# Attention: value products in two steps of each group of four, two quarters of the keys each

### What is the reference?

```python
# layer 0 (causal), B = 16, S = 512, H = 16, head width 16
scores = jnp.einsum('bhqd,bhkd->bhqk', q, k) * scale
scores = jnp.where(causal, scores, jnp.finfo(jnp.float32).min)
ex = jnp.exp(scores - jnp.max(scores, axis=-1, keepdims=True))
attn = ex / (jnp.sum(ex, axis=-1, keepdims=True) + 1e-08)
o = jnp.einsum('bhqk,bhkd->bhqd', attn, v)          # the value products
out = jnp.einsum('bsi,oi->bso', o, w_out) + b_out
x = _layernorm(x + out)
...
# layer 1: keys and values shared by all heads
scores = jnp.einsum('bhqd,bkd->bhqk', q, k) * scale
out = jnp.einsum('bhqk,bkd->bhqd', jax.nn.softmax(scores, axis=-1), v)
```

### Which lines change?

The value products of a group are made at `j == 1` (quarters 0 and 1 of the keys) and at `j == 2` (quarters 2 and 3) in place of one quarter at each of the four steps. The waits for exponentials, masks, values and the emptied bank stand at `j == 1`, and the signal that the products are done comes at `j == 2`.

```diff
+    SUMS_AT = (1, 2)
...
                             G = bp * GROUPS + gp
                             pp = par if bp is b else 1 - par
-                            if j == 0:
+                            if j not in SUMS_AT:
+                                return
+                            if j == SUMS_AT[0]:
 
                                 if causal:
                                     pe.wait_ge(masked, (bp * H) + gp * GH + GH)
...
                                 pe.wait_ge(v_evac, (bp + 1) * NV)
                                 at(pe, o_evac, G)
-                            kb = j
-                            q0 = kb * P if causal else 0
-                            c0 = start_of[kb]
-                            for hh in range(GH):
-                                head = gp * GH + hh if causal else 0
-                                mm = pe.matmul(o_ps[32 * hh:32 * hh + 32, 0, q0:S], vo[:, pp, kb, head, :],
-                                               probs[:, gp % 2, hh, c0:c0 + S - q0], start=kb == 0, stop=kb == TB - 1)
-                            if j == GH - 1:
+                            half = SUMS_AT.index(j) * (TB // 2)
+                            for kb in range(half, half + TB // 2):
+                                q0 = kb * P if causal else 0
+                                c0 = start_of[kb]
+                                for hh in range(GH):
+                                    head = gp * GH + hh if causal else 0
+                                    mm = pe.matmul(o_ps[32 * hh:32 * hh + 32, 0, q0:S], vo[:, pp, kb, head, :],
+                                                   probs[:, gp % 2, hh, c0:c0 + S - q0], start=kb == 0, stop=kb == TB - 1)
+                            if j == SUMS_AT[-1]:
                                 mm.then_inc(pv_done, 1)
```

### What does the profiler show before the change?

The page is one execution under the profiler, slowest core; times in us unless marked ns, Lnnn a source line. Parts: engine busy times, 40 slices in busy tenths (PEclk is TensorE's granted clock), DMA queues, the critical chain, the costliest instruction groups (busy, mean ns, idle before and its releaser), DMA issues. The chain is left out here.

```text
span 3640.0 us, 60278 instructions
## 1 busy us (share of the span) xinstructions
PE 2931.9 (81%) x19160; PEld 2160.6 (59%) x19160; DVE 2216.3 (61%) x5285; ACT 1827.4 (50%) x3453; POOL 1552.3 (43%) x1721
## 2 busy tenths in 40 slices
PE   5999999999965655299999417999999999996575
PEld 4667776777654544299999404445455445445564
DVE  4676766676743433444444456877877777873466
ACT  2555555555532222166666434666665665662154
POOL 5364645464436666388888530011111011013456
PEclk9999999999977777699999758999999999995589
DMA  4556565656425555488888873232332322213433
GB/s 102 112 114 117 120 109 112 117 117 112 92 83 175 169 170 172 123 142 145 146 143 144 203 246 69 66 69 53 76 65 53 76 64 53 71 38 125 148 101 93
DMA packets 296876, 410.20 MB, mean 113 GB/s; under 512 B 37246, under 2 KB 243583, under 8 KB 287360
## 3 DMA queue, kind: packets, MB, share of 16 engines
q1 hardware_dynamic: 238592, 317.44, 36.6%
q0 software_dynamic: 57984, 88.91, 12.1%
HBM read 214.31 MB, written 189.27 MB: 111 GB/s over the span
## 5 line engine op out<-in xcount | busy, mean ns | idle before, releaser
L480 ACT ACTIVATE l_probs<-l_ps_exp 128x512 f32<-128x512 f32 (+1 forms) x1792 | 952.3, 568 | 721.6 <-PE l_ps_exp L342 718.6
L319 PE MATMUL l_ps_max<-l_k_stack,l_q_stack 126*128 126x512 f32 (+3 forms) x2048 | 770.9, 396 | 77.9 <-DVE l_row_max L658 26.2
L658 DVE TENSOR_REDUCE l_row_max<-l_ps_max 128x1 f32<-128x512 f32 x1024 | 681.1, 686 | 226.2 <-PE l_ps_max L319 208.9
L342 PE MATMUL l_ps_exp<-l_q_stack,l_k_stack 128*128 128x512 f32 (+3 forms) x2048 | 694.8, 381 | 11.0 <-ACT l_probs L480 10.3
L319 PEld LDWEIGHTS l_ps_max<-l_k_stack,l_q_stack 126*128 126x128 f32 x2048 | 394.1, 193 | 290.0 <-DVE l_row_max L658 194.0
L366 PE MATMUL l_ps_o<-l_probs,l_v_ones 128*32 128x512 f32 (+3 forms) x4096 | 466.3, 528 | 21.3 <-POOL l_probs L707 11.8
L342 PEld LDWEIGHTS l_ps_exp<-l_q_stack,l_k_stack 128*128 128x128 f32 x2048 | 371.3, 192 | 109.9 <-ACT l_probs L480 43.7
L734 POOL TENSOR_TENSOR l_x_residual<-l_x_residual,l_b_out 128x1024 f32<-128x1024 f32 x32 | 76.3, 2384 | 701.0 <-DMA l_x_residual<-x 701.0
L707 POOL TENSOR_SCALAR_AFFINE_SELECT l_probs<-l_probs 128x384 f32<-128x384 f32 (+1 forms) x512 | 197.1, 410 | 332.7 <-ACT l_probs L480 332.7
L1752 POOL DMA_INDIRECT e_sorted_rows<-e_x_rows,e_positions x256 | 268.0, 1047 | 165.5 <-issue 141.9
L2067 POOL DMA_INDIRECT e_sum<-e_y_tile,e_x_tile x181 | 280.5, 1550 | 64.8 <-issue 50.9
(11 more groups left out here) (316 smaller groups left out, 6835.5 us busy)
## 6 DMA issues: line engine op xcount, KB each, us to landing
l_q_stack<-l_q_stacked SPq DMA_DIRECT2D x384, 128.0 KB, 4.3
e_x_tile<-e_sorted_rows SPq DMA_DIRECT2D x272, 138.0 KB
l_q_stacked<-l_q_parts SPq DMA_DIRECT2D x32, 1024.0 KB, 5.7
l_k_stack<-l_k_stacked SPq DMA_DIRECT2D x192, 128.0 KB, 5.5
l_x_to_turn<-x SPq DMA_DIRECT2D x32, 512.0 KB, 5.7
l_k_stacked<-l_k_parts SPq DMA_DIRECT2D x16, 1024.0 KB, 4.9
l_x_residual<-x SPq DMA_DIRECT2D x32, 512.0 KB, 5.7
x<-l_y_out SPq DMA_DIRECT2D x32, 512.0 KB, 4.6
```

What stands on the lines that cost most here:

```text
L319: mm = pe.matmul(m_ps[:, m_bank(part), col:col + w], qs[0:MAX_ROW, hm, qb * P:(qb + 1) * P], kr, start=True, stop=not causal)
L342: mm = pe.matmul(e_ps[:, e_bank(s, bk), col:col + w], kr, qs[:, s, q0:S], start=True, stop=True)
L480: act.activation(probs[:, g % 2, j, c * S:c * S + width[c]], e_ps[:, e_bank(s, c), 0:width[c]], ACT.Exp, scale=SCALE).then_inc(e_exped, 1)
L658: dve.tensor_reduce(col, m_ps[:, m_bank(part), :], AX.X, ALU.max).then_inc(m_reduced, 1)
```

### How fast was the old version?

| what | value |
| --- | --- |
| median of 3 runs | 3632.48 us (3630.81 to 3642.3) |
| the profiled execution: its own time, its span | 3641.8 us, 3640.0 us |
| layer 0 attention, 90 to 1170 us: TensorE / VectorE / ScalarE busy | 959.81 / 699.62 / 581.27 us of 1080 |
| layer 1 attention, 2240 to 3290 us: TensorE / VectorE / ScalarE busy | 984.95 / 816.30 / 644.19 us of 1050 |
| granted TensorE clock in these two stretches | 0.96 and 1.00 |
| layer 1, TensorE at the turn of x (L387) waiting for VectorE's `l_xT_lo` | 13.0 us, 14 times |
| layer 0, TensorE at the turn of x (L387) waiting for VectorE's `l_xT_lo` | 9.0 us, 13 times |
| layer 0, TensorE at the value products (L366) waiting for ScalarE's `l_o_raw` | 6.1 us, 14 times |

### What was predicted before the run?

TensorE was taken to bound both attention layers (busy 960 of 1080 us and 985 of 1050 us). The terms -27 - 14 - 10 + 15 + 19 gave -17 us, so 3615 us, between 3580 and 3655 us.

### Did it help?

New time over old: 1.0092, so slower.

| | before | after |
| --- | --- | --- |
| median | 3634.57 us (4 runs) | 3668.69 us (4 runs, 3664.56 to 3673.83) |
| ratio | 1 | 1.0092, 95% interval 1.007 to 1.0113 |
| profiled execution, span | 3640.0 us | 3667.2 us |
| mean granted TensorE clock | 0.908 | 0.897 |
| layer 0, first to last write of the normed output `l_y_out` | 189.0 to 1041.1: 852.1 us | 187.9 to 1053.5: 865.6 us |

The change made the kernel slower by 0.92%. In the two traces 13.5 us of the loss lie in layer 0 and 12.5 us in layer 1; nothing between them moved (the rest of the difference of 27.2 us between the spans lies ahead of and behind the two layers). The medians are 34.1 us apart: the profiled execution of the kernel before (3641.8 us) was slower than its median.

The account below looks back on a forecast made before the run.

Parts of the forecast that it names:

- Merging two blocks of products saves 0.15 us of fixed time each, 27 us in all: Both layers: a merged pair pays the fixed 0.15 us once; 38 us over 128 groups, of which 27 us counted.
- The waits for masks and for the emptied output bank vanish, 14 us: Group's first step: waits for masks (11.8 us) and `l_o_raw` (6.1 us) mostly vanish as products come later; 14 us saved.
- that at the turn of x, 10 us: Layer 1: the two turns of x move a block of products apart, hiding most of 13.0 us waiting for `l_xT_lo`; 10 us.
- In layer 0 the turn of x at step 8 waits about 1 us longer, 15 us in all: Layer 0, second turn of x: loses the 1.0 us block ahead, so its 0.69 us wait grows; 15 us over 15 bodies.
- In layer 1 three steps of scores in a row outrun VectorE by 0.3 us per group, 19 us in all: Layer 1: TensorE makes a step of scores in 2.49 us, VectorE needs 2.74 us; 19 us added over 64 groups.
- its two banks as slack: Layer 1, three steps of scores without products: VectorE has two banks of slack, within the 0.3 us per group estimate.
- TensorE bounds layer 1: Layer 1: TensorE taken as the bound, busy for 985 of 1050 us.
- The way to the other side: Merging saves nothing and layer 1's long stretches wait 1 us per group for VectorE: 3687 us, or 3655 if half do.

### Why was the prediction wrong?

I forecast 3615 us, 17 us faster. It came out at 3669 us, 34 us slower, outside the range of 3580 to 3655 us. Two things outweigh what the merging saves. In layer 0 one group's new order lengthens a wait from 0.69 to 1.76 us, and TensorE's clock then falls to 1.2 GHz in most bodies; with that one group changed the kernel took 29.1 us more. In layer 1 the new order makes TensorE wait for VectorE's row maxima; that layer's change alone cost 14.7 us, and turned into a gain of 22.4 us when the maxima were given half the work. The forecast's steps were these.

1. **Merging two blocks of products saves 0.15 us of fixed time each, 27 us in all.** Right. A merged block takes 1.85 us where two take 2.00 us, and the page's busy time of the products fell by 46.7 us. In layer 0 a body at full clock has 1.1 us less work for TensorE, about 15 us over the layer.

2. **The waits for masks and for the emptied output bank vanish, 14 us, and in layer 1 that at the turn of x, 10 us.** These waits did go: idle time ahead of the products fell from 21.3 to 2.9 us, and layer 1's 11.6 us at the turn of x are gone. But in layer 0 the 14 us did not come. There 21.7 us of waiting for the exponentials' banks (1.1 us before) took their place, which I did not foresee: with every group but the one at step 8 changed, TensorE was idle for 64.0 us of the layer, against 64.3 before. Even so that layer was 8.8 us faster, by its shorter products.

3. **In layer 0 the turn of x at step 8 waits about 1 us longer, 15 us in all.** The wait was sized rightly (8.3 to 21.1 us in the stretch measured, 0.69 to 1.76 us each), but the sum had nothing for what it does to the clock, and this is the main cause in layer 0. The longer wait stands just ahead of one for keys (1.41 us in one body), and after the two, in some bodies already after the first, the granted clock fell to 1.2 GHz for a while. A body of layer 0 takes 60.1 us before and 59.9 us after where the clock stayed at 1.00; the bodies with a drop took 60.3 to 63.7 us. Such drops followed step 8 in 1 of 13 bodies before and in 9 of 13 after. By the busy times of TensorE I estimate that the low clock cost about 17 us more than before in this layer. Two kernels show that this one group does it. With only the group at step 8 changed the kernel took 3667.1 us against 3638.0 us before, and the clock fell in 11 of 13 bodies; with all of layer 0 changed but that group it took 3632.0 us. That the wait in this group, and not something else in its order, makes the clock fall is an inference: the drop comes right behind the wait and ahead of the group's first merged block. By the Trainium skill, "TensorE: Matmul & The Clock Gate", section "HAM oscillation — how this bites in real kernels", waits between bursts of matmuls send the array back to its half clock and the next burst starts slow. The traces agree that the clock falls behind waits: the stretch behind these ran at a mean clock of 0.68 and 0.75.

4. **In layer 1 three steps of scores in a row outrun VectorE by 0.3 us per group, 19 us in all.** That TensorE would wait for VectorE was right, the size too small, and this is the main cause in layer 1. The change there costs 14.7 us when it stands alone (3652.2 against 3637.5 us). With the row maxima taken over half the columns, so that a reduction takes 421 ns in place of 685, the same change gains 22.4 us (3556.1 against 3578.6 us). The difference, 37.1 us over the 64 groups, is 0.58 us per group: about twice what I took. The timelines put the loss where I expected it: the part of a group that holds the three steps of scores without products lost 0.49 us against what the moved products would give, and the other part nothing. I let VectorE enter the long stretch with its two banks as slack and did not ask what it does during the merged blocks. It runs dry there, for 1.57 us where it was 0.73 us at a single block, and its waits for TensorE's scores grew by 30 us in layer 1 (169.4 to 199.3 us). That same halving of the reductions made the unchanged kernel 58.9 us faster, so "TensorE bounds layer 1", read from 985 of 1050 us busy, was itself too simple. The Trainium skill, "Trainium Kernel Development and Optimization", section "Performance Expectations", says as much: matmul busy time is a bad metric of how close a kernel is to its limit, because matmuls are pipelined. The traces bear that out: in layer 1 TensorE was busy for 898.0 us before and 914.8 us after, though the products took less time; the same score matmuls for the maxima took 440 ns on average before and 453 ns after (2350 to 3200 us of both traces), so part of the waiting counts as busy.

5. **The way to the other side.** I named waits for VectorE in layer 1 and priced the case at 3655 us. I did not name the clock. With layer 1 alone changed the kernel took 3652.2 us, inside the range; layer 0's loss carried it out.

What stays open: layer 0 lost 28.1 us with the one group changed and gained 8.8 us with all the others, while the full change cost 13.5 us in its trace rather than the 19.3 us of their sum. The idle times do add up (12.3 - 0.3 = 12.0 us, and 11.9 in the full change); the busy times, in which the low clock shows, do not (15.8 - 8.5 = 7.3 us, and 1.7). A drop followed 11 of 13 turns with the one group changed and 9 of 13 with all, and why it comes in one body and not in the next is not shown. Blocks at the steps 1 and 3 of layer 1 do not separate the length of the stretch from the length of the block, since they brought a wait of their own.

### What carries over to other kernels?

Work that is moved off a step also leaves the waits that it was hiding. Before moving a block, list every wait on a shared bank or a load that stands behind it, and add up those that come close together: here the clock fell behind such waits, and by the estimate above it cost more (about 17 us) than the idle time had grown by (11.9 us). Where one engine lives on what another makes, as VectorE here on TensorE's scores (busy for 746 and 898 of 965 us), even alternation fed both better than long stretches did. Merging blocks to save fixed time paid only when the other engine had slack, and the quick test is to shrink that engine's work and see whether the sign of the change turns.

### What did the runs show of the hardware?

Behind two waits of 1.76 and 1.41 us, with 1.2 us of matmuls between them, the granted clock fell to 1.2 GHz; in another body it fell behind one wait of 1.76 us alone, with the matmuls at 225.74 us. With 0.69 us at the first of the two places it mostly stayed up (10 of 13 bodies, in layer 0 with all groups but the one at step 8 changed). One body of that trace that kept its clock, with 0.69 and 1.20 us:

```profile
821.15 0.63 PE L394 MATMUL l_ps_x<-l_identity,l_x_to_turn 128*128 128x128 f32 x4 [0.69 <-DVE l_xT_lo L575]
823.54 0.33 PE L322 MATMUL l_ps_max<-l_k_stack,l_q_stack 126*128 126x128 f32 x1 [1.20 <-DMA l_k_stack<-l_k_stacked]
```

Bodies with a drop took 0.4 to 4 us more than those of the same trace without one, most of them 1.5 to 3.5 us. With the same wait of 1.8 us at the turn of x the drop came in most bodies but not in all: one of 60.5 us and one of 63.1 us follow each other in one trace.
